# One-hots that compare with values in PSUM, and two tiles in 20 supers fetched row by row by SyncE and ScalarE

## The chip, the core and the metric

One core of a Trainium2 chip. It has five engines with their own instruction streams: TensorE (PE; its weight loads are shown as PEld), VectorE (DVE), ScalarE (ACT), GpSimd (POOL) and SyncE (SP). They meet at semaphores. On-chip memory is SBUF (128 partitions) and PSUM (128 partitions x 8 banks of 512 fp32), which TensorE writes. DMAs are issued by SyncE and ScalarE (hardware_dynamic in the profile) or by GpSimd (software_dynamic). The metric is the device time of one execution in microseconds; smaller is better.

## What is computed

A graph layer with 12,500 nodes of 96 channels and 412,500 edges that are sorted by their destination `dst`; `_mlp` is matmul, bias, relu and a batch normalisation over all rows:

```
node_feat = _mlp(x, W_node, ...)
edge_feat = _mlp(edge_attr, W_edge, ...)
message   = _mlp(concat([x[src], x[dst], edge_feat]), W_msg, ...)
agg       = segment_sum(message, dst)
out       = layernorm(x + agg + node_feat)
```

For each edge a row of a table of nodes is thus needed at an arbitrary place (`src`), and one near the place of the edge before (`dst`).

## The kernel before

The edges are cut into 403 *supers* of 1024 edges, a super into 8 *tiles* of 128. First the kernel writes `tabA` (x times the src part of W_msg, 96 fp32 a row) and `tabB` (the same for dst) to HBM, takes the statistics of the edge features, and then enters the super loop (NIT = 20 iterations of PER = 20 supers, with the supers' steps written out, after three supers ahead of it). The final stage normalises and writes the nodes.

GpSimd gathers: for each tile one indirect DMA (L511) brings 128 rows of `tabA`, one a partition, into `G`, a ring of RS = 10 slots of one super each. Its stream is straight: 8 gathers a super for 403 supers, from the start of the kernel to its last super. Ahead of a super it waits until the super two before has landed, and until ScalarE has freed the slot (`slot_free`). The first 80 supers are gathered while the statistics run, and SyncE spills them to HBM; in the loop four steps of 20 (SPILLED = 1, 6, 11, 16) take such a super back (`Gs`), so GpSimd gathers 16 supers in 20 steps. The eight supers gathered first hold rows of x instead of `tabA`; their steps, in the first two iterations, have some more work on PE and ScalarE.

One step of the loop, for super n, on each engine:

- TensorE: the edge features (`zmm`, L797), the messages (`hmm`, L813 and L816: relu of the edge features times W, and the one-hot `OHT` times the window `Bw` of `tabB`), and `scat` (L824), which multiplies the messages with themselves and with the one-hot of their destinations.
- ScalarE: relu of the edge features (`relz`, L630), relu of the messages into `HXb` (`relh`, L637).
- VectorE: `sadd` (L1074, L1075: adds the result of `scat` to the sums), `oht` (L1049: one-hot with the destinations in the free dimension, 120 x 1024 bf16, from `dlB` and the column `iota_p`), `hpre` (L1061: PSUM of `hmm` plus the gathered `G` or `Gs`), `oh` (L1053: one-hot with the edges on the partitions, 128 x 320, from `iota_w` and `dloc`, into `HXb`).
- SyncE: the loads of step n, each behind a semaphore that frees its buffer: attributes `eaS` (L417), destinations `dlB` (L420), the first row of the window read into a register (L424) and the window `Bw` (L425), and ahead of a spilled step `Gs` (L428).

`oht` stands ahead of `hpre` in VectorE's stream, `relz` of the next super ahead of `relh`. `hpre` waits for the gathers of its super by count:

```
r = 3 + ring_step(u)
dve.wait_ge(gathered[r % 2], (NE // 2 + (PER - len(SPILLED)) // 2 * i + r // 2 + 1) * (16 * TS))
hpre(n, b, super_at(i, u))
```

Of the kernel before, what the change touches and what calls it, by code (L numbers as in the profile page):

```python
# [8 lines left out]
I32 = mybir.dt.int32  # L9
ALU = mybir.AluOpType  # L10
# [3 lines left out]
P = 128  # L14
TS = 8
SE = TS * P
LC = 4 * SE
W = 40
KB = 3 * W
KS = 36  # L20
KR = 39
PER = 20
SPILLED = (1, 6, 11, 16)
RAW = 8
EARLY = ((0, 1), (2, 3), (4,), (5, 6), (7,), (8, 9), (10,), (11, 12))
KZ = 96
RS = 10
# [15 lines left out]
def gnn_kernel(nc, x, xT, srcT, dstT, dst_rows, eaT, W_node, b_node, g_node, beta_node, W_edge, b_edge,  # L43
# [33 lines left out]
    with ExitStack() as ctx:  # L77
        def sb(name, shape, dt=F32):
            return ctx.enter_context(nc.sbuf_tensor(name, shape, dt))

        def sem(name):
            return ctx.enter_context(nc.semaphore(name))
# [3 lines left out]
        S = room[0:C1, 0:NP]  # L86
        G = sb("G", [P, RS, TS * C])
        Gs = sb("Gs", [P, TS * C])
        NDR = -(-(NS + 1) // P)
        X2w = sb("X2", [P, max(NQS * 4 * C, 2 * SPLIT)])  # L90
        X2 = X2w[:, 0:NQS * 4 * C]
# [153 lines left out]
        oh_done = sem("oh_done")  # L245
        hmm_done = sem("hmm_done")
        hpre_done = sem("hpre_done")
        hx_done = sem("hx_done")
        scat_done = sem("scat_done")
        xt_pe = sem("xt_pe")  # L250
        xt_copied = sem("xt_copied")
        sadd_done = sem("sadd_done")
        gen_set = sem("gen_set")
# [46 lines left out]
        def spilled_step(u):  # L300
            return u % PER in SPILLED
# [7 lines left out]

        def ring_step(u):  # L310
            return u - sum(u > v for v in SPILLED)

        def turn_at(i, u):

# [12 lines left out]
        def _(sp):  # L327
# [108 lines left out]
            for n in range(3):  # L436
                if n == 2:
                    sp.wait_ge(z_done, 1)
                load_ea(NE + n, n % 2)
                if n == 2:  # L440
                    sp.wait_ge(oht_done, 1)
                load_dl(NE + n, n % 2)
                if n == 2:
                    sp.wait_ge(hmm_done, 1)
                load_bw(NE + n, n % 2)
            with sp.Fori(0, NIT) as i:
                for u in range(PER):
                    n, b, s = PER * i + 3 + u, (u + 1) % 2, super_at(i, u)
                    sp.wait_ge(z_done, n - 1)
                    load_ea(s, b)  # L450
                    sp.wait_ge(oht_done, n - 1)
                    load_dl(s, b)
                    sp.wait_ge(hmm_done, n - 1)
                    load_bw(s, b)
                    if spilled_step(u + 1):
                        sp.wait_ge(hpre_done, n - 2)
                        load_spilled(super_at(i, u + 1))

            sp.wait_ge(z_done, NS - 1)
            load_ea(NS, 1)  # L460
# [33 lines left out]
        def _(pool):  # L494
# [11 lines left out]

            def gather(s, table):
                for t in range(TS):  # L510
                    pool.indirect_dma_start(G[:, s % RS, t * C:(t + 1) * C], None, table,  # L511
                                            bass.IndirectOffsetOnAxis(ap=idx_all[:, s * TS + t:s * TS + t + 1], axis=0))\
                        .then_inc(gathered[s % 2], 16)
# [8 lines left out]
                pool.wait_ge(a_out[k], 16 * (QT + (k == 0)))  # L522
            pool.wait_ge(sink_out, 16)
            for s in range(RAW, NS):
                pool.wait_ge(gathered[s % 2], 16 * TS * (s // 2))
# [45 lines left out]
        def _(act):  # L571
# [76 lines left out]
            relz(3, 1)  # L648
            act.wait_ge(scat_done, 1)
            relh(2, 0)  # L650
            for lo, hi, raw in ((0, RIT, True), (RIT, NIT, False)):
                with act.Fori(lo, hi) as i:
                    for u in range(PER):
                        n, b = PER * i + 3 + u, (u + 1) % 2
                        act.wait_ge(hmm_done, n)
                        if raw and spilled_step(u):
                            act.wait_ge(xt_pe, super_at(i, u) + 1)
                            act.activation(XT, ps[0:C, 0:2, :].rearrange("c b n -> c (b n)"), ACT.Copy)\
                                .then_inc(xt_copied, 1)
                        relz(n + 1, 1 - b)  # L660
                        act.wait_ge(scat_done, n - 1)
                        relh(n, b, not spilled_step(u))


            act.wait_ge(flag_done, 1)
# [238 lines left out]
        def _(dve):  # L904
# [151 lines left out]

# [43 lines left out]
            for lo, hi, raw in ((0, RIT, True), (RIT, NIT, False)):  # L1100
                with dve.Fori(lo, hi) as i:
                    for u in range(PER):
                        n, b = PER * i + 3 + u, (u + 1) % 2
                        dve.wait_ge(sadd_done, 2 * n - 4)
                        sadd(n - 2, b, super_at(i, u - 2))
                        dve.wait_ge(hmm_done, n)
                        oht(n + 1, 1 - b, turn_at(i, u + 1))
                        dve.wait_ge(hx_done, n - 1)
                        if raw and spilled_step(u):
                            hpre_raw(n, b)  # L1110
                        elif spilled_step(u):
                            dve.wait_ge(gs_in, 16 * (super_at(i, u) + 1))
                            hpre(n, b, None)
                        else:
                            r = 3 + ring_step(u)
                            dve.wait_ge(gathered[r % 2], (NE // 2 + (PER - len(SPILLED)) // 2 * i + r // 2 + 1) * (16 * TS))
                            hpre(n, b, super_at(i, u))
# [141 lines left out]
```

## Time and profile before

| | |
|---|---|
| time, median of 3 runs | 4275.84 us (4270.28 to 4278.74) |
| the profiled execution, its own time | 4274.95 us |
| its span, first to last instruction | 4273.1 us |
| busy: PE / PEld / DVE / ACT / POOL | 72% / 61% / 35% / 29% / 74% of the span |
| indirect gathers of `tabA` (L511) | 3160, 971 ns each in the mean |
| DMA | 441.71 MB, 103 GB/s in the mean |
| granted TensorE clock, mean | 0.842 |

The profile gives the busy time of each engine, what ended the idle time ahead of an instruction, and the chain of work that ended last. Times are us from the first instruction. "issue" is idle time for which the profile has no releaser. The super loop runs from about 864 us to 4195 us, the final stage from there to the end.

### The profile page before, as it was taken

The numbers are of one execution on the slowest core, as the hardware profiler recorded it, in microseconds if no ns is written. First come the engines' busy times: TensorE is split into PE (matmuls) and PEld (weight loads), VectorE is DVE, ScalarE is ACT, GpSimd is POOL, SyncE is SP. The second block draws the span as 40 slices with busy tenths as digits, with TensorE's granted clock in tenths as the row PEclk, the third lists the DMA queues.
The fourth block names the chain that finished last, engine by engine and source line by source line (L and its number), as shares of the span: only waits on it lengthen the run. The fifth ranks groups of instructions, "written<-read, shape, count | busy, mean of one in ns | idle before, by whom it ended". The sixth has DMA issues, their size and how long they took to land.

```text
span 4273.1 us, 60961 instructions
## 1 busy us (share of the span) xinstructions
PE 3066.1 (72%) x18852; PEld 2610.2 (61%) x18852; DVE 1489.2 (35%) x3303; ACT 1240.1 (29%) x1876; POOL 3166.4 (74%) x3284
## 2 busy tenths in 40 slices
PE   6678888077776777767777677777777677766767
PEld 5452222077776666666676676767667666666666
DVE  3569999022222222222222222222222222222224
ACT  1439998022222222212222221222222122221224
POOL 7777777777777777777777777777777777777774
PEclk9999999998887878878778878777888787788885
DMA  7755555343433333333333333433343333333331
GB/s 216 257 175 144 141 143 140 80 100 82 99 93 84 93 84 91 87 91 93 85 91 86 93 86 91 94 86 91 84 93 90 87 92 88 91 86 92 92 85 60
DMA packets 281604, 441.71 MB, mean 103 GB/s; under 512 B 124194, under 2 KB 133724, under 8 KB 277108
## 3 DMA queue, kind: packets, MB, share of 16 engines
q1 hardware_dynamic: 172285, 249.01, 19.4%
q0 software_dynamic: 103168, 158.67, 19.1%
q10 hardware_dynamic: 5932, 31.64, 3.1%
q8 instruction: 73, 1.20, 0.1%
q14 instruction: 146, 1.20, 0.1%
HBM read 379.72 MB, written 59.30 MB: 103 GB/s over the span
## 4 chain that ended last, share of the span: by engine, by line
POOL 71%; issue 25%; PE 1%; SPq 1%; DMA 1%; DVE 0%; ACT 0%; POOLq 0%; DVEq 0%; ACTq 0%
POOL G L511 71%; PE ps L733 1%; SPq L337 1%; DMA tabA<-Hpre 0%; PE ps L891 0%; POOL G L560 0%; DMA G<-tabA,idx_all 0%; POOLq L529 0%; DVE bst L1208 0%; DVE mv L1199 0%; PE ps L824 0%; ACT G L684 0%; ACT HXb L689 0%; DVE sd L1194 0%; SPq L333 0%
## 5 line engine op out<-in xcount | busy, mean ns | idle before, releaser
L511 POOL DMA_INDIRECT G<-tabA,idx_all x3160 | 3069.4, 971 | 1033.0 <-issue 1032.7
L824 PE MATMUL ps<-HXb 128*97 128x137 f32 x6448 | 1185.2, 356 | 902.9 <-DVE gacc L1075 873.1
L824 PEld LDWEIGHTS ps<-HXb 128*97 128x97 f32 x6448 | 1085.9, 220 | 942.8 <-DVE gacc L1075 909.9
L813 PEld LDWEIGHTS ps<-w3p,rO 97*128 97x128 f32 x6448 | 1067.5, 202 | 81.1 <-issue 36.8
L813 PE MATMUL ps<-w3p,rO 97*128 97x96 f32 x6448 | 1067.6, 299 | 6.0 <-DVE rO L1049 6.0
L637 ACT ACTIVATE HXb<-Hpre 128x768 f32<-128x768 f32 x403 | 342.1, 849 | 2385.8 <-issue 1676.2
L1061 DVE TENSOR_TENSOR Hpre<-ps,G 128x768 f32<-128x768 f32 x323 | 309.3, 958 | 2063.3 <-DMA G<-tabA,idx_all 1975.0
L816 PE MATMUL ps<-Bw,rO 120*128 120x96 bf16 x3224 | 682.4, 212 | 0.0
L630 ACT ACTIVATE rO<-ps 96x1024 f32<-96x1024 f32 x404 | 405.8, 1004 | 326.5 <-PE ps L797 326.2
L1032 DVE SCALAR_TENSOR_TENSOR rO<-ps,rO 96x1024 f32<-96x1024 f32 x403 | 461.7, 1215 | 0.6 <-ACT rO L622 0.5
L786 PE MATMUL ps<-room,weS 39*96 39x512 bf16 x806 | 402.1, 641 | 72.0 <-DMA room<-pieces 61.0
L622 ACT ACTIVATE rO<-ps 96x1024 f32<-96x1024 f32 x403 | 405.5, 1014 | 109.1 <-PE ps L786 65.9
L816 PEld LDWEIGHTS ps<-Bw,rO 120*128 120x128 bf16 x3224 | 422.4, 131 | 0.0
L797 PE MATMUL ps<-eaS,weS 96*96 96x512 bf16 x808 | 293.1, 450 | 108.1 <-DMA eaS<-pieces 98.3
L786 PEld LDWEIGHTS ps<-room,weS 39*96 39x96 bf16 x806 | 106.6, 174 | 366.8 <-DVE rO L1032 199.5
L1053 DVE TENSOR_TENSOR HXb<-iota_w,dloc 128x320 f32<-128x320 bf16 x404 | 198.0, 490 | 246.8 <-PE ps L824 246.2
L1049 DVE TENSOR_SCALAR rO<-dlB,iota_p 120x1024 bf16<-120x1024 bf16 x404 | 196.0, 485 | 98.1 <-DMA dlB<-dloc_rows 98.1
L797 PEld LDWEIGHTS ps<-eaS,weS 96*96 96x96 bf16 x808 | 117.6, 150 | 115.3 <-issue 111.0
L1074 DVE TENSOR_TENSOR room<-room,ps 97x40 f32 x403 | 77.5, 192 | 124.0 <-issue 92.8
L1075 DVE TENSOR_TENSOR gacc<-gacc,ps 97x96 f32<-97x96 f32 x403 | 99.3, 246 | 0.0
L751 PEld LDWEIGHTS ps<-w,room 97*128 97x128 f32 x200 | 50.7, 330 | 61.9 <-ACT ps L598 48.0
L511 POOL DMA_INDIRECT G<-in_x,idx_all x64 | 62.0, 969 | 25.2 <-issue 18.6
(128 smaller groups left out, 1016.5 us busy)
## 6 DMA issues: line engine op xcount, KB each, us to landing
dlB<-dloc_rows SPq DMA_DIRECT2D x404, 240.0 KB
G<-tabA,idx_all POOLq DMA_INDIRECT x3160
spill<-G SPq DMA_DIRECT2D x80, 384.0 KB, 4.8
Gs<-spill SPq DMA_DIRECT2D x80, 384.0 KB
room<-pieces ACTq DMA_DIRECT2D x101, 288.0 KB
eaS<-pieces SPq DMA_DIRECT2D x404, 72.0 KB
pieces<-X SPq DMA_DIRECT2D x24, 404.0 KB, 3.2
Bw<-tabB SPq DMA_DIRECT2D x403, 22.5 KB
```

The lines of the kernel that those rows point to most:

```text
L511: pool.indirect_dma_start(G[:, s % RS, t * C:(t + 1) * C], None, table, bass.IndirectOffsetOnAxis(ap=idx_all[:, s * TS + t:s * TS + t + 1] ...
L622: act.activation(Rst[b][:, 0:n], ps[0:C, 2 * b:2 * b + 2, :].rearrange("c b n -> c (b n)")[:, 0:n], ACT.Relu, accum_out=sumR[:, c:c + 1]). ...
L630: act.activation(rE[0:C, b, :], ps[0:C, 0:2, :].rearrange("c b n -> c (b n)"), ACT.Relu)\
L637: act.activation(HXb[:, b, :, 0:C], Hpre[:, b, :].rearrange("p (t c) -> p t c", t=TS), ACT.Relu)\
L786: last = pe.matmul(ps[0:C, 2 * b + g, :], weS[0:KR, :], eaL[:, k % 2, at:at + 512], start=True, stop=True)
L797: last = pe.matmul(ps[0:C, k, :], weS[:, :], eaS[:, b, 512 * k:512 * k + 512], start=True, stop=True)
L813: pe.matmul(o, rE[:, b, t * P:(t + 1) * P], w3p[:, :], start=True, stop=False)
L816: last = pe.matmul(o, OHT[:, b, t * P:(t + 1) * P], Bw[:, b, :], start=False, stop=True)
L824: last = pe.matmul(ps[0:C1, 6 + b, 0:HX], HXb[:, b, t, 0:C1], HXb[:, b, t, :], start=(t == 0), stop=(t == TS - 1))
L1032: dve.scalar_tensor_tensor(out=Rst[b][:, 0:n], in0=ps[0:C, 2 * b:2 * b + 2, :].rearrange("c b n -> c (b n)")[:, 0:n], scalar=0.0, in1=Rst[ ...
L1053: dve.tensor_tensor(HXb[:, b, :, C1:HX], iota_w[:, :].unsqueeze(1).to_broadcast([P, TS, W]), dloc[:, bass.ds(sup * TS, TS)].unsqueeze(2).t ...
L1061: dve.tensor_tensor(Hpre[:, b, :].rearrange("p (k n) -> p k n", k=2), ps[:, 2 + 2 * b:4 + 2 * b, 0:4 * C], src.rearrange("p (k n) -> p k n ...
```

## The change

1. Ahead of the loop VectorE writes the two columns `iota_w` and `iota_p` into unused columns (256 to 296) of PSUM banks 6 and 7. `oh` compares with the copy in PSUM instead of the one in SBUF. `oht` becomes a tensor_tensor of `dlB` (SBUF) and the column in PSUM, broadcast along the free dimension, where it was a tensor_scalar with a column in SBUF.
2. In step FETCHED = 19 of each iteration, two of the super's eight tiles (6 and 7) are not gathered by GpSimd. Their 256 rows are loaded into `GX` one DMA per row, 128 by SyncE (partitions 0 to 63) and 128 by ScalarE (64 to 127): in each of steps 3 to 18 either engine reads eight row numbers into registers and issues eight DMAs. The numbers come to `ridx` with one DMA of each engine at the iteration's start.
3. `hpre` of this super is done in three pieces, the last of which waits for the 256 rows.

```
+        def fetch_rows(eng, e, kind, i, u):
+            if not FROM <= u < FROM + 16:
+                return
+            j = (u - FROM) * ROWS
+            if j == 0:
+                eng.wait_ge(ridx_in[e], 16 * (i + 1))
+                eng.wait_ge(hpre_done, PER * i + 3)
+                eng.sem_inc(rows_turn[e], 1)
+            _, values = nc.values_load_multi_w_load_instructions(
+                ridx[e][0:1, j:j + ROWS], engines=[kind], min_val=0, max_val=NP,
...
+            for m in range(ROWS):
+                p = 64 * e + (j + m) // 2
+                eng.dma_start(GX[p:p + 1, m % 2, :], tabA[bass.ds(values[m], 1), :]).then_inc(rows_in[e], 16)
...
                     if spilled_step(u + 1):
                         sp.wait_ge(hpre_done, n - 2)
                         load_spilled(super_at(i, u + 1))
+                    fetch_rows(sp, 0, mybir.EngineType.SP, i, u)
...
-                for t in range(TS):
+                for t in range(TS - 2 * (s in fetched)):
                     pool.indirect_dma_start(G[:, s % RS, t * C:(t + 1) * C], None, table,
...
                         relh(n, b, not spilled_step(u))
+                        fetch_rows(act, 1, mybir.EngineType.Activation, i, u)
...
+            for b in range(2):
+                step(dve.tensor_copy(ps[:, 6 + b, IW:IW + W], iota_w[:, :]))
+                step(dve.tensor_copy(ps[:, 6 + b, IW + W:IW + W + 1], iota_p[:, :]))
...
-                dve.tensor_scalar(OHT[:, b, :], dlB[:, b, :], iota_p[0:KB, :], None, ALU.is_equal)\
+                dve.tensor_tensor(OHT[:, b, :], dlB[:, b, :],
+                                  ps[0:KB, 7 - b, IW + W:IW + W + 1].to_broadcast([KB, SE]), ALU.is_equal)\
                     .then_inc(oht_done, 1)
...
-                dve.tensor_tensor(HXb[:, b, :, C1:HX], iota_w[:, :].unsqueeze(1).to_broadcast([P, TS, W]),
+                dve.tensor_tensor(HXb[:, b, :, C1:HX], ps[:, 6 + b, IW:IW + W].unsqueeze(1).to_broadcast([P, TS, W]),
...
+            def hpre_fetched(n, b, sup, i):
+                dve.wait_ge(hmm_done, n + 1)
+                dve.tensor_tensor(Hpre[:, b, 0:4 * C], ps[:, 2 + 2 * b, 0:4 * C], G[:, sup % RS, 0:4 * C], ALU.add)\
+                    .then_inc(hpart_done, 1)
+                dve.tensor_tensor(Hpre[:, b, 4 * C:6 * C], ps[:, 3 + 2 * b, 0:2 * C], G[:, sup % RS, 4 * C:6 * C],
+                                  ALU.add).then_inc(hpart_done, 1)
+                for e in range(2):
+                    dve.wait_ge(rows_in[e], 16 * P * (i + 1))
+                dve.wait_ge(hpart_done, 2 * (i + 1))
+                dve.tensor_tensor(Hpre[:, b, 6 * C:8 * C], ps[:, 3 + 2 * b, 2 * C:4 * C],
+                                  GX[:, :, :].rearrange("p t c -> p (t c)"), ALU.add).then_inc(hpre_done, 1)
```

GpSimd's stream, before, from its last set-up instruction past the gathers (ISA are register and wait instructions; `flagi` is read behind the last super):

```order
L504 AFFINE_SELECT ident<-ident 128x128
L511 DMA G<-in_x,idx_all 128x96 x64
L511 DMA G<-tabA,idx_all 128x96 x3160
L535 TENSOR_LOAD flagi
L535 ISA x2
```

The same place with the change:

```order
L544 AFFINE_SELECT ident<-ident 128x128
L557 DMA G<-in_x,idx_all 128x96 x64
L557 DMA G<-tabA,idx_all 128x96 x3120
L581 TENSOR_LOAD flagi
L581 ISA x2
```

Nothing moved there; 40 gathers are gone, the last two of each 16th super of the loop.

SyncE's stream, before, in a step of the loop with no spilled super next (loads of one super, then the first of the next):

```order
L417 DMA eaS<-pieces 36x1x1024
L420 DMA dlB<-dloc_rows 120x1024
L424 ISA
L424 TENSOR_LOAD base
L424 ISA x2
L425 ISA
L425 DMA Bw<-tabB 120x96
L449 REGISTER_ALU
L417 ISA
```

With the change, in step 3, the first that fetches rows; the pair L347 ISA and L347 DMA stands eight times:

```order
L456 DMA dlB<-dloc_rows 120x1024
L460 ISA
L460 TENSOR_LOAD base
L460 ISA x2
L461 ISA
L461 DMA Bw<-tabB 120x96
L339 ISA
L342 TENSOR_LOAD ridx
L347 ISA
L347 DMA GX<-tabA 1x96
...
L488 REGISTER_ALU
L453 ISA
```

One load of numbers and eight row DMAs now stand between the window of this super and the attributes of the next. In ScalarE's stream the same ten instructions stand between `relh` of one super and `relz` of the next but one.

## Rows read from the trace of the kernel before

**Rows 1.** The chain that ended last, by engine.
```profile
POOL 71%; issue 25%; PE 1%; SPq 1%; DMA 1%; DVE 0%; ACT 0%; POOLq 0%; DVEq 0%; ACTq 0%
```

**Rows 2.** Waits of GpSimd: us in total, times, longest us.
```profile
POOL G L511 <- issue: 1051.2, 3220, 4.8
```

**Rows 3.** Groups, 864 to 4190 us: busy us, mean ns | idle before, releaser.
```profile
L511 POOL DMA_INDIRECT G<-tabA,idx_all x2570 | 2489.0, 968 | 838.1 <-issue 838.1
...
L630 ACT ACTIVATE rO<-ps 96x1024 f32<-96x1024 f32 x402 | 403.8, 1004 | 226.8 <-PE ps L797 226.4
L637 ACT ACTIVATE HXb<-Hpre 128x768 f32<-128x768 f32 x402 | 341.2, 849 | 2376.4 <-issue 1666.8 <-DVE Hpre L1061 642.7 <-DVE Hpre L1066 34.6
L1061 DVE TENSOR_TENSOR Hpre<-ps,G 128x768 f32<-128x768 f32 x322 | 308.3, 958 | 2054.2 <-DMA G<-tabA,idx_all 1965.9 <-PE ps L816 87.3 <-issue 1.0
...
L1049 DVE TENSOR_SCALAR rO<-dlB,iota_p 120x1024 bf16<-120x1024 bf16 x402 | 195.1, 485 | 0.1
...
L1075 DVE TENSOR_TENSOR gacc<-gacc,ps 97x96 f32<-97x96 f32 x401 | 98.8, 246 | 0.0
L1074 DVE TENSOR_TENSOR room<-room,ps 97x40 f32 x401 | 77.1, 192 | 119.5 <-issue 92.8 <-PE ps L824 24.1
```

**Rows 4.** Waits, 864 to 4190 us: us in total, times, longest us.
```profile
DVE Hpre L1061 <- DMA G<-tabA,idx_all: 1965.9, 298, 9.8
```

**Rows 5.** Line L511, in the loop, then 250 to 540 us: shortest/median/longest ns.
```profile
L511 POOL DMA_INDIRECT G<-tabA,idx_all x2570: 938/944/1427, 863.3 to 4189.1; - x198
...
L511 POOL DMA_INDIRECT G<-tabA,idx_all x228: 940/944/956, 249.7 to 539.9; - x114
```

**Rows 6.** Groups, 250 to 540 us: VectorE's costliest.
```profile
L1032 DVE SCALAR_TENSOR_TENSOR rO<-ps,rO 96x1024 f32<-96x1024 f32 x222 | 254.4, 1216 | 0.1
```

**Rows 7.** Timeline about 2217 to 2225 us: start us, us, instruction [idle before].
```profile
2217.62 0.48 DVE L1053 TENSOR_TENSOR HXb<-iota_w,dloc 128x320 f32<-128x320 bf16 x1
2217.70 1.23 POOL L511 DMA_INDIRECT G<-tabA,idx_all  x1 [0.30 <-issue]
...
2218.68 0.95 DVE L1061 TENSOR_TENSOR Hpre<-ps,Gs 128x768 f32<-128x768 f32 x1
...
2219.22 0.94 POOL L511 DMA_INDIRECT G<-tabA,idx_all  x1 [0.30 <-issue]
...
2224.47 0.48 DVE L1049 TENSOR_SCALAR rO<-dlB,iota_p 120x1024 bf16<-120x1024 bf16 x1
2224.50 1.27 POOL L511 DMA_INDIRECT G<-tabA,idx_all  x1 [0.31 <-issue]
```

**Rows 8.** Timeline of GpSimd at 907 and 4146 us.
```profile
906.58 1.07 POOL L511 DMA_INDIRECT G<-tabA,idx_all  x1 [0.30 <-issue]
...
4145.71 1.07 POOL L511 DMA_INDIRECT G<-tabA,idx_all  x1 [0.30 <-issue]
```

**Rows 9.** Timeline of GpSimd at 890 and 4081 us.
```profile
889.96 0.94 POOL L511 DMA_INDIRECT G<-tabA,idx_all  x1 [2.03 <-issue]
...
4080.97 0.94 POOL L511 DMA_INDIRECT G<-tabA,idx_all  x1 [2.11 <-issue]
```

**Rows 10.** Timeline of SyncE's queue, 2006 to 2010 us.
```profile
2006.50 0.37 SPq L425 DMA_DIRECT2D Bw<-tabB  x1
2007.14 0.83 SPq L417 DMA_DIRECT2D eaS<-pieces  x1
2009.28 0.35 SPq L420 DMA_DIRECT2D dlB<-dloc_rows  x1
```

**Rows 11.** Lines L424, L338, L582: shortest/median/longest ns, first and last start.
```profile
L424 SPq TENSOR_LOAD <-base x403: 427/434/568, 852.8 to 4172.1; - x135
...
L338 SPq DMA_DIRECT2D be<-in_b_edge x1: 303/303/303, 35.0 to 35.0; - x1
...
L582 ACTq DMA_DIRECT2D w<-in_b_msg x1: 642/642/642, 2.9 to 2.9; - x1
```

**Rows 12.** The chain that ended last, its pieces behind 4190 us.
```profile
4190.32 3.79 DMA G<-tabA,idx_all
```

More of the change, by code:

```diff
@@ L19 @@
 KB = 3 * W
+IW = 256
 KS = 36
@@ L24 @@
 RAW = 8
+FETCHED = PER - 1
+FROM, ROWS = 3, 8
 EARLY = ((0, 1), (2, 3), (4,), (5, 6), (7,), (8, 9), (10,), (11, 12))
@@ L88, in gnn_kernel @@
         Gs = sb("Gs", [P, TS * C])
+        GX = sb("GX", [P, 2, C])
+        ridx = [sb(f"ridx{e}", [1, P], I32) for e in range(2)]
         NDR = -(-(NS + 1) // P)
@@ L247, in gnn_kernel @@
         hpre_done = sem("hpre_done")
+        hpart_done = sem("hpart_done")
         hx_done = sem("hx_done")
@@ L250, in gnn_kernel @@
         xt_pe = sem("xt_pe")
+        ridx_in = [sem(f"ridx_in{e}") for e in range(2)]
+        rows_in = [sem(f"rows_in{e}") for e in range(2)]
+        rows_turn = [sem(f"rows_turn{e}") for e in range(2)]
         xt_copied = sem("xt_copied")
@@ L311, in ring_step, with is_fetched, load_rows_idx @@
             return u - sum(u > v for v in SPILLED)
+        def is_fetched(s):
+            return s >= NE + 3 and (s - NE - 3) % (PER - len(SPILLED)) == ring_step(FETCHED)
+        def load_rows_idx(eng, e, i):
+            with nc.allow_non_contiguous_dma(reason="indices of 64 rows"):
+                eng.dma_start(ridx[e][0:1, :].rearrange("o (p t) -> o p t", t=2),
+                              srcT[64 * e:64 * e + 64, bass.ds(super_at(i, FETCHED) * TS + 6, 2)].unsqueeze(0))\
+                    .then_inc(ridx_in[e], 16)
+        def fetch_rows(eng, e, kind, i, u):
[8 more added lines that the diff above has]
+                ridx[e][0:1, j:j + ROWS], engines=[kind], min_val=0, max_val=NP,
+                skip_runtime_bounds_check_because="src holds numbers of nodes")
+            for m in range(ROWS):
+                p = 64 * e + (j + m) // 2
+                eng.dma_start(GX[p:p + 1, m % 2, :], tabA[bass.ds(values[m], 1), :]).then_inc(rows_in[e], 16)
         def turn_at(i, u):
@@ L445, in _ @@
                 load_bw(NE + n, n % 2)
+            for b in range(4):
+                sp.wait_ge(a_out[b], 16 * (QT + (b == 0)))
             with sp.Fori(0, NIT) as i:
+                load_rows_idx(sp, 0, i)
                 for u in range(PER):
@@ L505, in _, with gathered_at @@
                                pattern=[[-1, P]], channel_multiplier=1).then_inc(consts, 1)
+            fetched = [s for s in range(NS) if is_fetched(s)]
+            def gathered_at(s):
+                return 16 * TS * (s // 2) - 32 * sum(f < s and f % 2 == s % 2 for f in fetched)
             def gather(s, table):
-                for t in range(TS):
+                for t in range(TS - 2 * (s in fetched)):
                     pool.indirect_dma_start(G[:, s % RS, t * C:(t + 1) * C], None, table,
@@ L524, in _ @@
             for s in range(RAW, NS):
-                pool.wait_ge(gathered[s % 2], 16 * TS * (s // 2))
+                pool.wait_ge(gathered[s % 2], gathered_at(s))
                 if RS <= s < NE + RS:
@@ L650, in _ @@
             relh(2, 0)
+            for b in range(4):
+                act.wait_ge(a_out[b], 16 * (QT + (b == 0)))
             for lo, hi, raw in ((0, RIT, True), (RIT, NIT, False)):
                 with act.Fori(lo, hi) as i:
+                    load_rows_idx(act, 1, i)
                     for u in range(PER):
@@ L1115, in _ @@
                             r = 3 + ring_step(u)
-                            dve.wait_ge(gathered[r % 2], (NE // 2 + (PER - len(SPILLED)) // 2 * i + r // 2 + 1) * (16 * TS))
-                            hpre(n, b, super_at(i, u))
+                            if r % 2 == 0:
+                                short = 32 * (u == FETCHED)
+                                dve.wait_ge(gathered[0], (NE // 2 + r // 2 + 1) * (16 * TS) - short
+                                            + ((PER - len(SPILLED)) // 2 * (16 * TS) - 32) * i)
+                            else:
+                                dve.wait_ge(gathered[1], (NE // 2 + (PER - len(SPILLED)) // 2 * i + r // 2 + 1) * (16 * TS))
+                            if u == FETCHED:
+                                hpre_fetched(n, b, super_at(i, u), i)
+                            else:
+                                hpre(n, b, super_at(i, u))
                         dve.wait_ge(scat_done, n)
```

## The prediction

> **What bounds the kernel now.** I read the chain that ended last first. It is GpSimd: 71% of the span is L511, the indirect gather, and another 25% is "issue" [rows 1], which in the waits of GpSimd is again L511: idle time before a gather, named after no other engine [rows 2]. So GpSimd goes from one gather to the next and nobody holds it up. In the super loop (864 to 4190 us) it runs 2570 gathers, busy 2489.0 us and idle 838.1 us, together the whole stretch [rows 3]. VectorE waits there 1965.9 us, 298 times, for just these gathers [rows 4]: the consumers are early, the ring holds at most the super that has just landed, and nine of its ten slots are free again. Nine slots are some 90 us of gathers, so a consumer may be late by tens of us before GpSimd feels it.
>
> A super of the loop costs a gathering GpSimd eight gathers, and 16 of 20 supers gather. One iteration (20 supers) takes (4190 - 864) / 20 = 166.3 us.
>
> Then I asked what one gather costs. Its median is 944 ns, its mean in the loop 968, its longest 1427 [rows 3, 5]. Between 250 and 540 us, where VectorE is busy with L1032, which reads PSUM and one SBUF operand for 1216 ns, 228 gathers stay between 940 and 956 ns [rows 5, 6]. So something in the loop stretches some gathers. The timeline shows what: the gather at 2217.70 takes 1.23 us while the one-hot L1053 runs from 2217.62 to 2218.10, the one at 2224.50 takes 1.27 us beside L1049 (2224.47 to 2224.95), and the one at 2219.22 takes 0.94 us although L1061, which reads PSUM and SBUF, runs from 2218.68 to 2219.63 [rows 7]. The surplus is the end of the VectorE instruction less the gather's start, less about 0.125 us: 2218.10 - 2217.70 - 0.125 = 0.28 against 0.29; 2224.95 - 2224.50 - 0.125 = 0.33 against 0.33. The gather has one point, 0.125 us in, at which it stands until a one-hot is finished. Only L1053 and L1049 do this, both with nothing but SBUF operands; every VectorE instruction of the loop that reads PSUM leaves gathers alone.
>
> **The change, part by part.** 1. 40 gathers fewer (two tiles in 20 supers). Each costs 0.944 us and the 0.30 us ahead of it [rows 5, 7]: 40 x 1.244 = 49.8 us. GpSimd also stops 23 times in the loop for 2 to 4 us, once in about 112 gathers, the first time before 889.96 and the last before 4080.97 [rows 9]; 40 gathers fewer are a third of such a stop, 0.9 us.
>
> 2. Both one-hots take one operand from PSUM. If they then behave as L1061 and L1074 do, the stretches go: 2570 x (968 - 944) ns = 62 us. Bounds: nothing, if PSUM makes no difference (a longer L1049 is then a loss, see the rivals), and 62 us. I take 62, since the new forms are what L1061 and L1074 are now: one operand in PSUM, one in SBUF.
>
> The one-hots' own time: from L1075 (96 elements, 246 ns) and L1061 (768, 958) an instruction of this kind costs 1.06 ns an element and 144 ns. That makes 0.48 us for L1053's 320 elements (0.48 now, [rows 7]), and 1.23 us for L1049's 1024 (0.485 now, [rows 3]): 0.74 us more per super. VectorE then has, per super, 0.96 + 0.48 + 1.23 + 0.25 + 0.19 = 3.1 us of an iteration's average 8, so it stays idle more than half of the time; the cover is the wait for the gather [rows 4]. Without that cover it would be 400 x 0.74 = 300 us.
> The Trainium skill speaks against this edit (VectorE: DVE Perf Modes, "Why PSUM operands drop a tier"): an operand in PSUM takes the fast modes away. For L1049 that is one element per cycle, an estimate by that page of 1024 / 0.96 GHz = 1.07 us and a fixed part, against my 1.23 us from rows; by either the sum is the same, as both are hidden.
>
> 3. Row fetches. In 16 of 20 steps SyncE and ScalarE each load eight numbers from SBUF and issue eight DMAs of one row, 2560 each in all. They are on GpSimd's path only if an engine that issues them falls behind for good. The price of one: issues of a single row took 0.30 us (be, SyncE) and 0.64 us (b_msg, ScalarE, while SyncE issued too); Bw's issue, the one with an address from a register, took 0.37 us, and the next issue began 0.2 to 0.3 us after it [rows 10, 11]. I take 0.5 us a row, nearest to Bw, with ends 0.4 and 0.9. The load of one number takes 0.43 us [rows 11]; for eight I take 0.5, with 3.5 us (eight single loads) as the upper end. A burst is then 4.5 us, ends 3.7 and 10.7.
> ScalarE: 20 x (1.00 + 0.85) = 37 us of activations in an iteration [rows 3], with 16 bursts 109 us. SyncE: 0.37 + 0.83 + 0.35 + 0.43 of issues and load per super, near 3 us with the register steps between, 60 us an iteration; with 16 bursts 132 us. An iteration of GpSimd will take 166.3 - (49.8 + 62 + 0.9) / 20 = 160.7 us. Both fit. What queues behind a burst is the next attribute load on SyncE and the next relu L630 on ScalarE. In the pairs that hold a super from the spill (two supers in 10 us) SyncE and ScalarE will need up to 15 and 13 us and lag by 3 to 5 us; the following three single supers, with 2 to 3 us to spare each, give it back, and the ring's 90 us cover it. The packets are nothing: 16 rows of 384 bytes beside a super's 1024.
>
> 4. hpre of the fetched super in three pieces: 0.55 + 0.35 + 0.35 us against 0.96, some 0.4 us with the waits between, 20 times, hidden but for the last. Last comes the tail. Now the last gather starts at 4190.32, lands 3.79 us later, and 79 us of final stage follow [rows 12]. The last super is a fetched one: its last rows are issued by ScalarE after the relu of the super before it, land about when its six gathers do (0.96 + 0.85 + 4.5 = 6.3 us after that super's hpre begins and a landing behind it, against 6 x 1.244 = 7.5 us), and it ends in the third piece. I add 1 us, 4 if a burst takes 8.
>
> Sum: 49.8 + 62 + 0.9 - 1 = 111.7 us off the profiled execution's 4274.95, which makes 4163 us; that execution lies 0.9 us under the median of the runs (4275.84), so I leave it at **4163**. Own range of this case: 4156 to 4172.
>
> **Rivals.** *SyncE or ScalarE becomes the bound* (slower). Place: the burst. SyncE sets the pace when 60 + 16 x burst exceeds 160.7, from a burst of 6.3 us, and eats the whole gain at 6.6 us (0.77 us a row); each 0.1 us more is 32 us. At 7 us: 172 us an iteration, 4275 + 20 x 5.7 = 4389. For it: 0.64 us for a row when both engines issued. Against: the other single row took 0.30 and the issue with an address from a register 0.37, and the pace is lost only if nearly all rows are dear.
> A rule of the Trainium skill is the mechanism that could do it (Perfetto Trace Analysis, "DMA Instruction — HWDGE (DVE, Sync)"): the descriptor generator is locked for exclusive use while one instruction uses it. Were there one for both engines, their issues would queue.
> In rows: (256 x 0.37 + 20 x 1.55) = 126 us of issuing in an iteration, below 160.7; it needs 0.5 us of holding per row to bind. Chance of this rival 10%, of which 7 in the slower part.
>
> *PSUM changes nothing for the gather* (the edit doesn't do what it says; also slower). I counted 62 gathers stretched by an L1049, the first at 906.58, the last at 4145.71 [rows 8], 14 us together, the rest by L1053. With L1049 2.5 times as long, hits and waits both grow 2.5-fold: 14 x 6.4 = 89, 75 us more. 4275 - 49.8 + 75 = 4300. Against: 0.94 us beside L1061. 4%.
>
> *Half of it*: one of the two forms still holds gathers, say L1053, which is 48 of the 62 us: 4211. 8%.
>
> *The gathers aren't the bound once faster*, another wait taking over a part: 4175 to 4220, 2%.
>
> **Chances.** Forecast 76%, rivals as given. The range for 8 in 10 takes the forecast's own and the half case: 4150 to 4215. Faster by over 0.2% (about what a measurement of this kernel can tell from no change, 8.5 us): 0.76 + 0.08 + 0.02 + 0.02 = 0.88; within it 0.01; slower 0.07 + 0.04 = 0.11.
>
> **What would show it.** L511 x3120 with mean and median both near 944 and none above 1000 in the loop; L1049's successor at about 1.2 us, L1053's at 0.48; VectorE still waiting for gathers in nearly all gathered supers; bursts of 4 to 5 us on both queues; the last gather near 4078. Wrong would be: stretched gathers beside the one-hots, GpSimd waiting for slots, or SyncE without a gap between bursts.

## The result and the profile after

The changed kernel takes **4115.98 us** (median of 4 runs, 4114.36 to 4119.58) beside 4275.66 of before on the same chip: a ratio of 0.9629, 95% interval [0.9612, 0.9646]. The forecast was 4163 with a range of 4150 to 4215. The change is faster, as forecast, but it gains 160 us where 112 were forecast, and the time lies below the range.

The profiled execution has a span of 4114.7 us against 4273.1. I read it in the order of the prediction. The chain that ended last, by engine, and the waits of GpSimd and of VectorE for the gathers (us in total, times, longest), of the changed kernel; they answer to [rows 1, 2, 4]:

```profile
POOL 71%; issue 25%; PE 1%; SPq 1%; DMA 1%; DVE 1%; ACT 0%; POOLq 0%; DVEq 0%; ACTq 0%
```
```profile
POOL G L557 <- issue: 995.3, 3174, 4.4
...
DVE Hpre L1116 <- DMA G<-tabA,idx_all: 1232.8, 242, 8.5
```

L557 is the gather (L511 before), L1116 is `hpre` (L1061 before). GpSimd still has 71% of the chain; VectorE still waits for gathers, 1232.8 us in place of 1965.9. The bound has not moved, it has become shorter.

The groups of the loop, 864 to 4033 us (busy us, mean ns | idle before, releaser), which answer to [rows 3]; L1103 is `oht` and L1108 is `oh`:

```profile
L557 POOL DMA_INDIRECT G<-tabA,idx_all x2531 | 2388.2, 944 | 782.8 <-issue 780.7 <-ACTq L682 2.1
...
L1103 DVE TENSOR_TENSOR rO<-dlB,ps 120x1024 bf16<-120x1024 bf16 x402 | 488.7, 1216 | 81.3 <-DMA dlB<-dloc_rows 80.1 <-issue 0.2
...
L1116 DVE TENSOR_TENSOR Hpre<-ps,G 128x768 f32<-128x768 f32 x303 | 290.2, 958 | 1421.6 <-DMA G<-tabA,idx_all 1232.8 <-PE ps L866 188.2 <-issue 0.3
...
L1108 DVE TENSOR_TENSOR HXb<-ps,dloc 128x320 f32<-128x320 f32 x402 | 195.1, 485 | 235.6 <-PE ps L874 234.4
```

Nearly the whole gain stands in the first row. GpSimd's busy time falls from 2489.0 [rows 3] to 2388.2 us, 100.8 less; its idle time from 838.1 to 782.8, 55.3 less. In these windows it runs 39 gathers fewer (the 40th falls to the window's edge). At 0.944 us those are 36.8 us of the busy time; the other 64.0 are the mean, 968 to 944 ns. The ordinary idle time ahead of a gather is 0.305 us in both traces, so 39 gathers take 11.9 us of idle time with them. **The remaining 43.4 us of idle time are what the prediction did not have.** Worked out for each kernel by itself: 838.1 - 2570 x 0.305 = 54 us above the ordinary idle time before, 782.8 - 2531 x 0.305 = 11 us after. I call this sum the stops, and give it for each run below.

GpSimd's timeline at two places (start us, us, instruction [idle before]). The first shows the first four gathers of the super in which the kernel before had its third stop of the loop, 2.04 us ahead of the second gather, at 1177.65; here nothing is left of it. The second place shows that a stop of full length does still occur:

```profile
1168.01 0.94 POOL L557 DMA_INDIRECT G<-tabA,idx_all  x1 [0.30 <-issue]
1169.26 0.94 POOL L557 DMA_INDIRECT G<-tabA,idx_all  x1 [0.30 <-issue]
1170.50 0.94 POOL L557 DMA_INDIRECT G<-tabA,idx_all  x1 [0.30 <-issue]
1171.75 0.94 POOL L557 DMA_INDIRECT G<-tabA,idx_all  x1 [0.30 <-issue]
...
2132.47 0.94 POOL L557 DMA_INDIRECT G<-tabA,idx_all  x1 [0.30 <-issue]
2137.02 0.94 POOL L557 DMA_INDIRECT G<-tabA,idx_all  x1 [3.62 <-issue]
```

Of 23 stops over 1 us in the loop ([rows 9] show the first and the last) five are left. The last gather starts at 4033.21 in place of 4190.32 [rows 12], and 81.5 us follow it in place of 82.8.

The gather's line in the loop (shortest/median/longest ns, first and last start), which answers to [rows 5], and the loads of eight numbers:

```profile
L557 POOL DMA_INDIRECT G<-tabA,idx_all x2531: 938/944/961, 863.5 to 4033.2; - x195
```
```profile
L342 SPq TENSOR_LOAD <-ridx x320: 700/748/854, 901.5 to 4011.9; - x160
L342 ACTq TENSOR_LOAD <-ridx x320: 711/723/771, 915.2 to 4029.6; - x160
```

The longest gather is 961 ns; before it was 1427 [rows 5].

SyncE's queue in the changed kernel over one step, to be held beside [rows 10]:

```profile
2014.05 3.17 SPq L347 DMA_DIRECT2D GX<-tabA  x8
2017.47 0.83 SPq L453 DMA_DIRECT2D eaS<-pieces  x1
2018.41 0.46 SPq L456 DMA_DIRECT2D dlB<-dloc_rows  x1
2019.92 0.37 SPq L461 DMA_DIRECT2D Bw<-tabB  x1
2021.26 3.15 SPq L347 DMA_DIRECT2D GX<-tabA  x8
```

Eight rows are issued in 3.2 us, one every 0.41, behind a load of eight numbers of 0.75.

### The profile page after: what moved, and what is told of

It reads as the page before. It is cut to its first block, busy times and chain, and to the rows that moved or that the text cites. A ratio compares the mean times of both kernels' runs of the same rounds, so it can differ in the third digit from the quotient of the medians.

```text
span 4114.7 us, 77251 instructions
## 1 busy us (share of the span) xinstructions
PE 3223.6 (78%) x18852; PEld 2722.2 (66%) x18852; DVE 1800.1 (44%) x3347; ACT 1267.8 (31%) x1876; POOL 3063.4 (74%) x3244
## 4 chain that ended last, share of the span: by engine, by line
POOL 71%; issue 25%; PE 1%; SPq 1%; DMA 1%; DVE 1%; ACT 0%; POOLq 0%; DVEq 0%; ACTq 0%
POOL G L557 71%; PE ps L783 1%; SPq L373 1%; PE ps L941 0%; DMA tabA<-Hpre 0%; DMA G<-tabA,idx_all 0%; POOL G L606 0%; POOLq L575 0%; DVE bst L1283 0%; DVE mv L1274 0%; PE ps L874 0%; SPq L369 0%; ACT G L734 0%; ACT HXb L739 0%; DVE sd L1269 0%
## 5 line engine op out<-in xcount | busy, mean ns | idle before, releaser
L557 POOL DMA_INDIRECT G<-tabA,idx_all x3120 | 2966.6, 951 | 978.8 <-issue 976.7
L863 PEld LDWEIGHTS ps<-w3p,rO 97*128 97x128 f32 x6448 | 1232.9, 232 | 74.6 <-issue 22.7
L863 PE MATMUL ps<-w3p,rO 97*128 97x96 f32 x6448 | 1267.3, 335 | 0.0
L874 PE MATMUL ps<-HXb 128*97 128x137 f32 x6448 | 1119.7, 341 | 186.0 <-DVE gacc L1142 173.6
L874 PEld LDWEIGHTS ps<-HXb 128*97 128x97 f32 x6448 | 1032.4, 210 | 214.0 <-DVE gacc L1142 199.1
L1116 DVE TENSOR_TENSOR Hpre<-ps,G 128x768 f32<-128x768 f32 x303 | 290.2, 958 | 1421.6 <-DMA G<-tabA,idx_all 1232.8
L866 PE MATMUL ps<-Bw,rO 120*128 120x96 bf16 x3224 | 744.5, 231 | 0.0
L847 PE MATMUL ps<-eaS,weS 96*96 96x512 bf16 x808 | 288.9, 443 | 512.8 <-DMA eaS<-pieces 304.8
L1103 DVE TENSOR_TENSOR rO<-dlB,ps 120x1024 bf16<-120x1024 bf16 x404 | 491.2, 1216 | 176.8 <-DMA dlB<-dloc_rows 175.6
L866 PEld LDWEIGHTS ps<-Bw,rO 120*128 120x128 bf16 x3224 | 478.6, 148 | 0.0
L847 PEld LDWEIGHTS ps<-eaS,weS 96*96 96x96 bf16 x808 | 85.7, 136 | 583.1 <-issue 367.9
L1108 DVE TENSOR_TENSOR HXb<-ps,dloc 128x320 f32<-128x320 f32 x404 | 196.0, 485 | 235.6 <-PE ps L874 234.4
L557 POOL DMA_INDIRECT G<-in_x,idx_all x64 | 61.9, 967 | 25.2 <-issue 18.6
```

Of the source, the lines that this page charges most:

```text
L847: last = pe.matmul(ps[0:C, k, :], weS[:, :], eaS[:, b, 512 * k:512 * k + 512], start=True, stop=True)
L863: pe.matmul(o, rE[:, b, t * P:(t + 1) * P], w3p[:, :], start=True, stop=False)
L866: last = pe.matmul(o, OHT[:, b, t * P:(t + 1) * P], Bw[:, b, :], start=False, stop=True)
L874: last = pe.matmul(ps[0:C1, 6 + b, 0:HX], HXb[:, b, t, 0:C1], HXb[:, b, t, :], start=(t == 0), stop=(t == TS - 1))
L1103: dve.tensor_tensor(OHT[:, b, :], dlB[:, b, :], ps[0:KB, 7 - b, IW + W:IW + W + 1].to_broadcast([KB, SE]), ALU.is_equal)\
L1116: dve.tensor_tensor(Hpre[:, b, :].rearrange("p (k n) -> p k n", k=2), ps[:, 2 + 2 * b:4 + 2 * b, 0:4 * C], src.rearrange("p (k n) -> p k n ...
```

## The experiments

**Which part takes the stops away?** One kernel has the one-hots' part of the change alone, one the fetch alone (the change with the one-hots of the first diff below undone). The third has the one-hots' part and, in the 16 steps where the change fetches, 34 semaphore increments on SyncE and on ScalarE, so that their loops are as long as the changed ones, without a load or a DMA:

```diff
-                dve.tensor_scalar(OHT[:, b, :], dlB[:, b, :], iota_p[0:KB, :], None, ALU.is_equal)\
+                dve.tensor_tensor(OHT[:, b, :], dlB[:, b, :],
+                                  ps[0:KB, 7 - b, IW + W:IW + W + 1].to_broadcast([KB, SE]), ALU.is_equal)\
...
-                dve.tensor_tensor(HXb[:, b, :, C1:HX], iota_w[:, :].unsqueeze(1).to_broadcast([P, TS, W]),
+                dve.tensor_tensor(HXb[:, b, :, C1:HX], ps[:, 6 + b, IW:IW + W].unsqueeze(1).to_broadcast([P, TS, W]),
```
```diff
+                    if 3 <= u < 19:
+                        for _ in range(34):
+                            sp.sem_inc(pad_sem[0], 1)
```

> Only the one-hots in PSUM, all tiles gathered by GpSimd. In the changed kernel GpSimd's stops of 2 to 4 us, one per 126 recorded instructions, are nearly gone from the loop (some 44 us), beside the stretched gathers (62 us) and the 40 gathers (50 us). Theory one (the stops go because of what SyncE and ScalarE do now): here the stretched gathers go and the 23 stops stay, 4275.7 - 62 = 4213 us. Theory two (the one-hots held GpSimd at the stops too): the stops go here, 4275.7 - 62 - 44 = 4170 us.

> Only the row fetches, the one-hots compare in SBUF as before. Theory one: the stops go here, the stretched gathers (some 250, 62 us in total) stay: 4275.7 - 50 - 44 = 4182 us. Theory two: the stops stay, 4275.7 - 50 = 4226 us.

> One-hots in PSUM, no row fetches, all tiles gathered by GpSimd; in the 16 steps of an iteration in which the changed kernel fetches rows, SyncE and ScalarE each carry 34 semaphore increments that nobody waits for, so that their loops are as long in instructions as in the changed kernel, with no DMA and no load. Theory one in the form that long loops of SyncE and ScalarE (which fetch their instructions again in each iteration) take GpSimd's stops away: 4213 - 44 = 4169 us and the instruction queue q14 shows about 400 packets of 8 KB as in the changed kernel. In the form that the row DMAs do it: 4213 us and 23 stops.

The gather's group in the loop of the one-hots alone, of the fetch alone, and of the padded loops:

```profile
L512 POOL DMA_INDIRECT G<-tabA,idx_all x2568 | 2423.8, 944 | 841.4 <-issue 841.4
```
```profile
L557 POOL DMA_INDIRECT G<-tabA,idx_all x2531 | 2443.7, 965 | 783.3 <-issue 781.5 <-ACTq L682 1.8
```
```profile
L516 POOL DMA_INDIRECT G<-tabA,idx_all x2568 | 2422.9, 943 | 834.4 <-issue 834.1 <-ACTq L641 0.3
```

One-hots alone: 4211.86 us, ratio 0.9854 [0.9839, 0.9869]; the mean is 944 and the stops are all there, 841.4 - 2568 x 0.305 = 58 us. Fetch alone: 4177.94, ratio 0.9775 [0.9762, 0.9788]; the mean stays at 965, and the stops are 11 us. So each part does one thing: the operand in PSUM takes the stretches, the fetch takes the gathers and the stops; that the one-hots had held GpSimd at the stops (theory two) is refuted. Padded loops: 4207.93, ratio 0.9842 [0.9829, 0.9856], 51 us of stops. The padding did lengthen the loops: the profile's instruction queue q14 moved 437 packets of 8 KB in this kernel, 397 in the change and 146 before. Longer instruction streams on SyncE and ScalarE do not take the stops away.

**The rows, or GpSimd's shorter stream?** The fetch part does two things: SyncE and ScalarE fetch, and GpSimd issues six gathers in one super of 16. The next two kernels each do one of them. In the first GpSimd gathers all eight again and the rows are still fetched; in the second nothing is fetched, so that two tiles of 128 edges in 20 supers lack their node part:

```diff
-                for t in range(TS - 2 * (s in fetched)):
+                for t in range(TS):
```
```diff
-                    fetch_rows(sp, 0, mybir.EngineType.SP, i, u)
...
-                        fetch_rows(act, 1, mybir.EngineType.Activation, i, u)
```

> The changed kernel with GpSimd's two gathers put back: SyncE and ScalarE still load the numbers and fetch the 128 rows in 16 steps of each iteration, and VectorE still takes the two tiles from GX, but GpSimd gathers all eight tiles of every super again (the two land in G and are read by nobody). The row theory (what SyncE and ScalarE now do takes GpSimd's stops away) expects the 40 gathers back and nothing else: 4116 + 40 x 1.244 = 4166 us, with about 5 stops over 1 us in the loop. The stream theory (the stops go because GpSimd itself has two gathers fewer in 20 supers, which shifts its instructions against whatever stops it) expects the stops back too: 4166 + 44 = 4210 us, with 23 stops of 2 to 4 us, each 112 gathers after the one before. In between (4180 to 4195) would mean that both have a part.

> The changed kernel without the rows: GpSimd gathers six tiles in every twentieth super as in the change, but SyncE and ScalarE load no numbers and fetch nothing; GX is set to zero once, so the two tiles of those 20 supers lack their node part (this part of the computation is left out). The stream theory expects no stops as in the change: 4114 to 4119 us, about 5 stops over 1 us. The row theory expects the 23 stops back: 4116 + 44 = 4160 us.

The kernel before took 4287.05 us on the chip of these two, so the ratios are to be compared, not the times. Rows and all gathers: 4215.83, ratio 0.9835 [0.9822, 0.9849], not to be told from the one-hots alone (0.9854). Six gathers without rows: 4127.09, ratio 0.9634 [0.9621, 0.9647], not to be told from the whole change (0.9629). The gather's group of each:

```profile
L557 POOL DMA_INDIRECT G<-tabA,idx_all x2572 | 2432.8, 946 | 836.7 <-issue 834.9 <-ACTq L682 1.8
```
```profile
L555 POOL DMA_INDIRECT G<-tabA,idx_all x2526 | 2383.3, 943 | 787.2 <-issue 786.3 <-ACTq L680 0.9
```

Stops: 52 us with the rows, 17 without them. The row theory is refuted. Of the stream theory the first half is shown: **the stops go because GpSimd itself issues six gathers in one super of 16.** How that hides them is the last question below. The first of the two also prices the fetch as such: 5120 row DMAs, 640 number loads and the split hpre cost nothing here that shows beyond the two intervals, which overlap.

**What do the stops count?** In every kernel with eight gathers a super a stop lies 112 gathers (14 supers) behind the last, from the 15th super on, always ahead of the second gather of a super. It is not time that is counted: from stop to stop, 14 supers, it is 145 us before and 138 us in the change, in the mean. Four kernels on the one-hots alone (4211.86) change what might be counted: a semaphore increment ahead of each super's gathers (which was packed into the super's wait, so that it is no test of the count), the increment between the fourth and the fifth gather (an instruction of its own), the tile of indices moved by 96 bytes, and the wait for a free slot put three gathers earlier, where a gather carries it. The last move was also made to the whole change.

```diff
+                if s >= NE + RS:
+                    for _ in range(1):
+                        pool.sem_inc(pool_pad, 1)
```
```diff
+                    if s >= NE + RS and t == 3:
+                        pool.sem_inc(pool_pad, 1)
```
```diff
-        idx_all = sb("idx_all", [P, srcT.shape[1]], I32)
+        idx_all = sb("idx_all", [P, srcT.shape[1] + 24], I32)[:, 24:]
```
```diff
+                    if t == 4 and NE + RS <= s + 1 < NS:
+                        pool.wait_ge(slot_free, s + 1 - NE - RS + 1)
...
-                if s >= NE + RS:
-                    pool.wait_ge(slot_free, s - NE - RS + 1)
```

> The one-hots in PSUM, all tiles gathered by GpSimd, and one semaphore increment more on GpSimd ahead of every super's gathers in the loop: 10 instructions per super in place of 9, otherwise as the one-hots alone (4212 us). If what stops GpSimd counts its instructions (126 recorded ones from stop to stop), the stops come 12.6 supers apart, about 25 of them in the loop, at changing places of the super; a stop may be covered at some of these places, so 4165 to 4215 us. If it counts supers or gathers, the stops stay 14 supers and 112 gathers apart: 23 stops and 4210 to 4215 us. The row theory, too, expects 4210 to 4215, since no row is fetched.

> The one-hots in PSUM, no rows, all tiles gathered by GpSimd, and one semaphore increment between the fourth and the fifth gather of every super in the loop, which stands as an instruction of its own (in the run before, the increment was packed into the super's wait, so that GpSimd's instructions stayed at nine per super): ten per super. If GpSimd's stops come by its instructions (128 from one to the next, two of them not recorded), they now lie 12.6 supers, about 101 gathers, apart, about 25 in the loop, and at a place of the super that drifts. If they come by supers, gathers or time, they stay 112 gathers apart. Time 4165 to 4215 us by the first, 4210 to 4215 by the second.

> The one-hots in PSUM, no rows, and the tile of the gathers' indices placed 96 bytes (24 gathers) further in SBUF. If the stops hang on the place of an index in SBUF, each comes 24 gathers earlier than in the one-hots alone (at gathers 761, 873, ... in place of 785, 897, ...); by instructions, supers or time nothing moves: 23 stops, 112 gathers apart, at the same gathers, 4212 us.

> The one-hots in PSUM, no rows, and GpSimd's wait for a free slot moved ahead by three gathers: it stands in the fifth gather of the super before, which carries it itself, so that the wait is no instruction any more: eight per super in place of nine. By instructions the stops come 126 gathers (15.75 supers) apart, 20 in the loop, at a drifting place of the super, and some may be covered: 4165 to 4207 us. By supers or gathers they stay 112 gathers apart: 4210 to 4215 us. The ring has over 75 us in hand, so the earlier wait itself costs nothing by either.

> The changed kernel with the same move of the wait (eight instructions per super, six in the supers whose two tiles are fetched). If fewer instructions mean fewer blocks for GpSimd to wait for and the place of the stops still shifts, 4105 to 4125 us; if the place that the nine instructions gave the stops was what covered them, up to 20 stops of 2 to 4 us come back: up to 4165 us. By a rule of supers or gathers it is the changed kernel: 4114 to 4119 us.

In the order of the texts: 4219.52 us, ratio 0.9845 [0.9832, 0.9859] (on the chip whose kernel before took 4287.05); 4209.18 and 4212.5, one run each; 4210.67, ratio 0.9847 [0.9833, 0.986]; and for the whole change with the wait moved 4113.47, ratio 0.9626 [0.9613, 0.964], not to be told from the change itself. The first four keep 23 stops over 1 us (55 to 57 us), 112 gathers apart, at the same gathers, with 9, 10, 9 and 8 instructions per super; the fifth keeps 10 us. So it is neither GpSimd's instructions nor, as far as a shift of 96 bytes tells, the place of an index that is counted. The Trainium skill (Runtime: NRT & Kernel Launch, "Instruction fetch mechanics") describes an instruction memory that is refilled in blocks of instructions, at a cost that is mostly hidden. A stop at such a block's end would have moved with the count, and these did not: no run here ties the stops to it.

**How do six gathers hide them?** One kernel leaves a single tile out (seven gathers and no rows, so that one tile in 20 supers lacks its node part). One leaves the number of gathers alone and only issues the last two of every 16th super of the ring behind the first four of the next. One fetches three tiles, with 12 rows a step and engine, and also asks where SyncE stops following.

```diff
-FROM, ROWS = 3, 8
+FROM, ROWS, TF = 3, 12, 3
...
-                for t in range(TS - 2 * (s in fetched)):
+                for t in range(TS - TF * (s in fetched)):
```
```diff
+                order = [(s, t) for t in range(TS - 2 * held(s))]
+                if held(s - 1):
+                    order[4:4] = [(s - 1, t) for t in range(TS - 2, TS)]
```

> As the run with six gathers and no rows, but only one tile is left to be fetched: seven gathers in every twentieth super, nothing fetched, so one tile of 128 edges in 20 supers lacks its node part (left out). If each gather less in a super covers 1.25 us of the stops that follow (those of 2.1 us would keep 0.85 us, those of 3.6 us 2.35 us), some 28 us of stops stay in the loop and the time is 4116 + 20 x 1.244 + 17 = 4158 us. If any shorter super hides them as two gathers do: 4141 us. If two are needed for any effect: 4141 + 44 = 4185 us.

> The one-hots in PSUM, no rows, nothing left out: the last two gathers of every sixteenth super of the ring are issued later, after the first four of the next super, so that these two supers issue six and ten gathers between their waits in place of eight and eight; the number of gathers and instructions stays. If the shape of the supers is what moves the stops under cover, 4168 to 4175 us with about 5 stops over 1 us; if GpSimd must have fewer gathers in all, 4212 us with 23 stops.

> The change with three tiles of the twentieth super fetched in place of two: SyncE and ScalarE load 12 numbers and fetch 12 rows in each of the 16 steps, GpSimd gathers five tiles there. If GpSimd still sets the pace, 20 gathers fewer (24.9 us) and the last 6 to 10 us of stops gone: 4081 to 4091 us. If SyncE becomes what the others wait for (2.9 us of loads a step, a number load of 0.75 us or more and 12 rows at 0.41 us: 8.6 us in steps of 7.6 us), up to 1 us in each of 16 steps of 20 iterations: 4090 to 4400 us, and PE's wait for eaS grows.

Seven gathers: 4159.53 us, one run, where 1.25 us of cover for each missing gather had given 4158. Its gather's group, then two neighbouring stops with eight gathers (one-hots alone), then the same two supers with seven, then one place of the kernel with six and no rows, where a larger stop keeps a rest (that a smaller one is wholly gone, the first place of the change's timeline shows):

```profile
L555 POOL DMA_INDIRECT G<-tabA,idx_all x2549 | 2405.2, 944 | 808.0 <-issue 806.8 <-ACTq L680 1.2
```
```profile
1167.62 0.94 POOL L512 DMA_INDIRECT G<-tabA,idx_all  x1 [0.30 <-issue]
1170.77 0.94 POOL L512 DMA_INDIRECT G<-tabA,idx_all  x1 [2.21 <-issue]
...
1314.26 0.94 POOL L512 DMA_INDIRECT G<-tabA,idx_all  x1 [3.94 <-issue]
```
```profile
1169.12 0.95 POOL L555 DMA_INDIRECT G<-tabA,idx_all  x1 [0.30 <-issue]
1170.90 0.94 POOL L555 DMA_INDIRECT G<-tabA,idx_all  x1 [0.83 <-issue]
...
1311.56 0.94 POOL L555 DMA_INDIRECT G<-tabA,idx_all  x1 [2.39 <-issue]
```
```profile
1578.44 0.94 POOL L555 DMA_INDIRECT G<-tabA,idx_all  x1 [0.30 <-issue]
1580.54 0.94 POOL L555 DMA_INDIRECT G<-tabA,idx_all  x1 [1.16 <-issue]
```

With eight gathers the stops alternate, about 2.1 and 3.5 us, ahead of a super's second gather. With seven they are shorter by 1.25 to 1.5 us and lie ahead of its third gather, with six by some 2.5 us and ahead of its fourth, so that the smaller of the two kinds is gone and the larger keeps at most about 1.1. Counted from the start of the super's first gather, a stop ends after 2.98 to 4.88 us with eight gathers (one-hots alone), after 2.94 to 5.10 with seven, and where one is still seen ahead of a fourth gather, after 4.08 to 4.60 with six and no rows. **What stops GpSimd ends at its old time, and GpSimd still has one or two more gathers in hand to run meanwhile.**

How many it has in hand can be read from the places. With the supers numbered from 0 in GpSimd's stream, all these stops of the loop lie in supers 84, 98, 112 and so on to 392, the multiples of 14, with six, seven or eight gathers alike. With six or seven they are whole, ahead of the second gather, in supers 84, 98, 210 and 322 only (the one of 3.62 us above is in 210), and none of the 14 supers ahead of these four is a short one; ahead of each of the others one is. So GpSimd is held, if at all, ahead of the 112th gather behind the second gather of the super 14 before: the beginning of a stop keeps to a count of gathers, its end to the super. In sum the loop's stops are 58 us with eight gathers, 808.0 - 2549 x 0.305 = 31 with seven, 11 to 17 with six.

The reordered kernel took 4214.92 us (one run), its stops 112 gathers apart and whole: moving two gathers from one super to the next does nothing, GpSimd must have fewer gathers.

Three tiles: **4522.02 us**, ratio 1.0573 [1.0558, 1.0588], slower than before, and worse than its expectation's upper end. The chain that ended last, by engine; PE's wait for the attributes and GpSimd's for a slot; SyncE's queue over two steps:

```profile
SPq 50%; issue 22%; POOL 14%; PE 9%; DMA 2%; ACTq 1%; DVE 1%; ACT 1%; DVEq 0%; POOLq 0%
```
```profile
PE ps L847 <- DMA eaS<-pieces: 893.5, 265, 94.1
...
POOL G L557 <- ACTq L682: 374.8, 136, 9.2
```
```profile
2021.89 0.84 SPq L453 DMA_DIRECT2D eaS<-pieces  x1
...
2025.92 4.80 SPq L347 DMA_DIRECT2D GX<-tabA  x12
2031.02 0.83 SPq L453 DMA_DIRECT2D eaS<-pieces  x1
2031.97 0.49 SPq L456 DMA_DIRECT2D dlB<-dloc_rows  x1
2033.90 0.39 SPq L461 DMA_DIRECT2D Bw<-tabB  x1
2035.53 4.80 SPq L347 DMA_DIRECT2D GX<-tabA  x12
2040.60 0.85 SPq L453 DMA_DIRECT2D eaS<-pieces  x1
```

SyncE needs 9.1 and 9.6 us from one load of eaS to the next, PE waits 893.5 us for eaS (304.8 in the change), and GpSimd waits 374.8 us for slots (2.1 in the change). The loop's iteration is (4346.1 - 864) / 20 = 174 us. A burst with its load takes 6.0 us on SyncE, which leaves 174 - 16 x 6.0 = 78 us an iteration for the loads beside it. Some of these are SyncE's own waits for its buffers (nearly all of them in the loop), here of the change and then of three tiles:

```profile
SPq L460 <- PE ps L866: 409.9, 152, 17.0
...
SPq L456 <- DVE rO L1103: 18.4, 20, 4.3
```
```profile
SPq L460 <- PE ps L866: 221.7, 68, 17.1
...
SPq L456 <- DVE rO L1103: 3.8, 5, 1.2
```

With three tiles they are 11 us an iteration, so the loads themselves take 67 us, not the 60 of the prediction. In the change SyncE waits 21 us of an iteration's 158, which is 1.3 us for each of 16 bursts; if the 78 us are all needed, the pace is lost from a burst of (158 - 78) / 16 = 5.0 us, against 4.2 in the change. So by these two estimates two tiles fit with 0.8 to 1.3 us per burst to spare, and three do not; no run has a burst between 4.2 and 6.0 us. No kernel run here beats the change by a measurable amount.

## Why the prediction was wrong, point by point

**The step that failed** stands at the end of part 1: "40 gathers fewer are a third of such a stop, 0.9 us". It took the stops as something that falls due per gather and costs the same each time. They end by the super, every 14 supers whatever a super holds, and their price depends on how many gathers GpSimd can still run until then. The term measured 43.4 us where the sum had 0.9; that is 42.5 of the 47 us between 4163 and 4116. The rest is mostly the tail, 1.3 us shorter where 1 us longer was forecast, and 64.0 in place of 62 us of stretches. The prediction had the number in its own rows: the idle time ahead of the gathers held 54 us above the ordinary, and a term of that size was passed over with one assumption, without a bound on either side. With a bound (nothing to 54 us taken away) the forecast's own range would have reached down to 4110.

**The bound** held: GpSimd is 71% of the chain before and after.

**The gathers**: 40 x 1.244 = 49.8 us; by the trace's count and means 36.8 + 11.9 for the 39 in the windows.

**The stretches**: 62 us forecast for both one-hots, 64.0 in the change, and the one-hots alone gave the same (mean 944). The rivals "PSUM changes nothing" and "half of it" are refuted by the longest gather, 961 ns. The Trainium skill (SBUF — State Buffer, "SBUF: two separate sides") says that VectorE and GpSimd share a port pair as a lock, which an instruction of VectorE with two operands in SBUF holds against a GpSimd instruction that reads SBUF. The trace agrees as far as the operands go: with one of them in PSUM no gather is held. By that rule the lock holds for a whole instruction; the rows of before show the gather standing at one point only, about 0.125 us in [rows 7], and the measurement decides.

**The one-hots' own time**: 1.23 and 0.48 us forecast, 1216 and 485 ns measured; hidden, as VectorE still waits for gathers.

**The bursts**: 4.5 us forecast, 4.2 on SyncE and 4.1 on ScalarE measured (mean from the start of the load to the end of the eighth issue). A row was cheaper (0.41 against 0.5), the load dearer (0.75 against 0.5). The engines did not become the bound: GpSimd waited 2.1 us in all for a slot. The mechanism that the first rival leaned on was not seen: 1124 of 2560 row issues of ScalarE began while SyncE was in an issue of its own, and they took 0.21 us in the median, as the others did, and 260 against 244 ns in the mean. The Trainium skill (Perfetto Trace Analysis, "DMA Instruction — HWDGE (DVE, Sync)") says that the generator is locked for exclusive use while an instruction uses it. If it is one for both engines, the issue times here show no queueing that costs more than these 16 ns in the mean. But the rival's own formula, with 60 us for the rest of SyncE's iteration, was too kind: three tiles measured 67 without the waits and 78 with them, and the margin is 0.8 to 1.3 us per burst, not 1.8. That the fetch stayed hidden was thus in part luck: a burst cheaper than forecast made up for some of what the rest cost more.

**What stays open**: what stops GpSimd every 14 supers, and why the beginning of a stop goes by gathers and its end by supers. Excluded by runs are SyncE's and ScalarE's instructions and DMAs, GpSimd's instruction count, a shift of the indices by 96 bytes, and the issue order alone. No run changes how the gathers' own transfers are queued or when they land, so a limit there is neither shown nor excluded. The stops are read from profiled executions only.

## What to carry to other kernels

Idle time of the bounding engine that recurs at a fixed step is a term of the sum like any other: add it up, ask what it counts, and bound it from both sides before calling it unchanged. When work is moved from one engine to another, one kernel that does the new work without leaving out the old and one that leaves out the old without doing the new tell which of the two moves the time. Work moved to idle queues is free only as long as it fits into a step: fetching two tiles cost nothing that could be measured, a third made the kernel 406 us slower.

## What was not expected of the hardware

The stops of 2 to 4 us on GpSimd's gathers come every 112 gathers (14 supers) in streams of eight per super, whether GpSimd has 8, 9 or 10 instructions per super, and shrink by about 1.25 us for each gather left out of one super in 16. A load of eight numbers from SBUF took 0.75 us and one of twelve 0.98 (medians on SyncE) where a single number took 0.43 [rows 11], so a further number costs some 0.05 us. Single-row DMAs left SyncE every 0.41 us and ScalarE every 0.37 us, in both engines at once.
